# A graph layer's edge loop with fixed buffer addresses, and the first 25 nodes instead of 75 counted without gathers

**Trace summary.** How to read it: one execution, slowest core, us unless ns; L and a number is a source line. 1 busy time by engine, 2 the same in 40 slices (tenths; PEclk the granted TensorE clock), 3 DMA queues, 4 the chain that set the end, 5 groups by cost and what they waited for, 6 DMA issues and landing times.

```text
span 1701.8 us, 35416 instructions
## 1 busy us (share of the span) xinstructions
PE 1400.2 (82%) x5839; PEld 799.0 (47%) x5840; DVE 889.0 (52%) x2539; ACT 422.5 (25%) x1300; POOL 555.4 (33%) x600
## 2 busy tenths in 40 slices
PE   2778887888888788887888738998699979997998
PEld 1546643444444444444444415565344454445555
DVE  8566466666665565655555358943620150004666
ACT  2311122222223232232333212311100140014433
POOL 3210077777776565554555540000000000000000
PEclk7699999999999999999999969999799999999999
DMA  3410044444443343332333320000000000001000
GB/s 98 124 30 1 1 120 132 130 130 131 132 130 108 103 115 103 102 96 83 98 97 94 87 56 1 1 0 28 2 0 0 0 0 0 0 0 49 13 24 25
DMA packets 41688, 103.94 MB, mean 61 GB/s; under 512 B 10754, under 2 KB 23945, under 8 KB 41565
## 3 DMA queue, kind: packets, MB, share of 16 engines
q0 software_dynamic: 25776, 86.40, 18.6%
q1 hardware_dynamic: 15789, 16.15, 3.3%
HBM read 96.75 MB, written 5.76 MB: 60 GB/s over the span
## 4 chain that ended last, share of the span: by engine, by line
PE 37%; issue 33%; DVE 11%; DMA 8%; POOL 3%; DVEq 3%; ACTq 2%; ACT 2%; POOLq 0%; SPq 0%
DMA mid<-h_table,slots 7%; PE bank L1552 7%; PE bank L1547 6%; PE bank L1825 3%; PE bank L1615 3%; PE bank L1627 3%; DVE mid L808 3%; POOL mid L501 3%; PE bank L1708 3%; PE bank L1579 2%; DVE low L898 2%; DVE low L895 2%; PE bank L1698 2%; DVEq L808 1%; PE bank L1806 1%
## 5 line engine op out<-in xcount | busy, mean ns | idle before, releaser
L501 POOL DMA_INDIRECT mid<-h_table,slots x527 | 505.1, 958 | 424.7 <-ACT slots L1196 316.5
L1552 PE MATMUL bank<-mid,rows 128*100 x1324 | 405.8, 388 | 0.0
L808 DVE TENSOR_SCALAR mid<-rows,low 128x500 uint16 x662 | 245.4, 371 | 239.3 <-PE bank L1547 180.6
L1547 PE MATMUL bank<-mid 128*128 x662 | 253.2, 382 | 138.5 <-DVE mid L808 80.9
L1779 PE MATMUL bank<-adj,mid 125*128 (+1 forms) x1200 | 257.3, 376 | 10.4 <-DVE mid L978 9.8
L811 DVE SCALAR_TENSOR_TENSOR rows<-node_no,dst_of,low 128x100 f32 (+1 forms) x662 | 212.6, 321 | 65.1 <-PE bank L1552 58.7
L1547 PEld LDWEIGHTS bank<-mid 128*128 x662 | 63.7, 96 | 329.4 <-issue 322.7
L1552 PEld LDWEIGHTS bank<-mid,rows 128*100 128x100 f32 x1324 | 178.8, 166 | 41.8 <-issue 5.5
L1779 PEld LDWEIGHTS bank<-adj,mid 125*128 (+1 forms) x1200 | 116.8, 97 | 150.4 <-DVE mid L978 10.1
L1196 ACT ACTIVATE slots<-src_of (+1 forms) x527 | 107.9, 205 | 319.7 <-PE bank L1552 202.5
L484 POOL TENSOR_TENSOR rstd<-veps,half 125x4 f32 (+1 forms) x20 | 20.4, 1018 | 324.5 <-DVE veps L595 324.5
(11 more groups left out here) (295 smaller groups left out, 1614.5 us busy)
## 6 DMA issues: line engine op xcount, KB each, us to landing
mid<-h_table,slots POOLq DMA_INDIRECT x527, 2.9
h_table<-adj SPq DMA_DIRECT2D x5, 560.0 KB
X<-in_x SPq DMA_DIRECT2D x5, 448.0 KB
out_dram<-X SPq DMA_DIRECT2D x5, 448.0 KB
mid<-in_L_ffn_w SPq DMA_DIRECT2D x2, 1024.0 KB
rows<-in_L_gnn_basis SPq DMA_DIRECT2D x1, 1024.0 KB
adj<-in_L_ffn_eW SPq DMA_DIRECT2D x1, 512.0 KB
adj<-in_L_ffn_eb SPq DMA_DIRECT2D x1, 500.0 KB
```

Of the source, the lines that this page charges most:

```text
L501: pool.indirect_dma_start(ring[:, u, :], None, h_table, bass.IndirectOffsetOnAxis(slots[:, u:u + 1], 0)).then_inc(gathered[u], 16)
L808: nc.vector.tensor_scalar(hot_key[:, bass.ds(at + u, 1), :].rearrange("p a n -> p (a n)"), key_win[:, deep, :], key_of[:, c], None, ALU.is ...
L1547: mm(bank[deep][:, 0:KEYS], ring16[:, at, 2 * D:2 * ROW].rearrange("p a n -> p (a n)"), hot_key[:, bass.ds(key_at + u, 1), :].rearrange("p ...
L1552: mm(bank[3 + deep][0:BW, 0:D], hot_rel[:, u, :], ring[:, at, 0:D].rearrange("p a n -> p (a n)"), start=new and u == 0, stop=True, skip_gr ...
```

**Starting point.**

| what | us |
|---|---|
| median of 3 runs | 1701.94 |
| the profiled execution, its own time | 1703.46 |
| its span | 1701.8 |
| TensorE busy in the span | 1400.2 (82%) |
| VectorE busy | 889.0 (52%) |
| GpSimd busy | 555.4 (33%) |
| 527 gathers (L501) | 505.1, mean 958 ns |
| 662 visits, key product (L1547) | 253.2, mean 382 ns |
| 662 visits, feature product (L1552), two records each | 405.8, mean 388 ns |
| 200 records of the counts' products (L1627), 100 to 230 us | 44.4, mean 380 ns |

**Task.**

```python
# setup: dst = sorted(int(2500 * uniform(80000) ** 2)), src uniform, 8 edge types, 4 bases
def _L0_gnn_ref(x, src, dst, etypes, basis, comp, loop_weight, bias_param):
    W = jnp.einsum('rb,bio->rio', comp, basis)
    H = jnp.einsum('ni,rio->nro', x, W)
    msg = H[src, etypes]
    agg = jax.ops.segment_sum(msg, dst, num_segments=N_NODES)
    out = agg + x @ loop_weight + bias_param
    return out
...
x = x + _L0_gnn_ref(_layernorm(x), src, dst, edge_type_8, ...)
x = x + _L0_ffn_ref(_layernorm(x), ...)
x = x + _L1_gnn_ref(_layernorm(x), edge_index, ...)   # aggregates over the same edges
x = x + _L1_ffn_ref(_layernorm(x), ...)
```

**Change tried.**

- `FG` goes from 3 to 1: 25 nodes are counted without gathers, in 5 small groups, and 99 groups are gathered.
- The counts' products with rows and bases, and VectorE's reduction of the counts, are issued behind the first gathered groups, one after each, in bank 7. There are now two sets of them.
- A pair of visits reads its one-hot matrices at fixed buffers: buffers 0 and 1 for a group's first pair, 2 and 3 for every later pair. `hot_rel` has 4 buffers instead of 2. For a pair in buffers 2 and 3, VectorE waits until the pair before has been multiplied; before, it could write a key matrix four visits ahead.
- VectorE writes both key matrices and then both relation matrices; TensorE waits for the whole pair, and issues both key products and then both feature products.
- The ring's address is a byte offset kept in a register, and the loop's register is the ring's position.
- The groups' words are read five at a time, once for each tile of 125 nodes, instead of one by one.

The diff, cut to its core (memory layout, and widths of a last set that is only partly filled, are left out):

```diff
-FG = 3
+FG = 1
 HGP, HSL = 5, 3
 HGN = FG * GP // HGP
-HBN = HGN // HSL
+HBN = -(-HGN // HSL)
 HBW = HSL * HGP
+HW = [min(HSL, HGN - b * HSL) * HGP for b in range(HBN)]
...
-        ring16 = mid.anew().take(RING * ROW, P, BF16).rearrange("p (u n) -> p u n", u=RING)
+        ring_bytes = mid.anew().take(RING * ROW, P, U8)
...
-        hot_rel = rows.take(2 * BW).rearrange("p (u n) -> p u n", u=2)
+        hot_rel = rows.take(KBUF * BW).rearrange("p (u n) -> p u n", u=KBUF)
...
+        def tile_words(engine, g):
+
+            _, words = nc.values_load_multi_w_load_instructions(visit[0:1, bass.ds(g + VOFF, JT)], engines=[engine.engine],
+                                                                min_val=VISIT_MIN, max_val=VISIT_MAX)
+            return words
...
             for h in range(HGN):
@@ -792,24 +799,22 @@
                 end = known(dve, to_reg, first + (v >> 13), 5, PRE + CH)
                 with dve.Fori(first, end, 2) as c:
                     head_hots(h, c)
-                if h % HSL == 0 and h:
-                    head_counts(h // HSL - 1)
-            head_counts(HBN - 1)
             dve.reg_mov(made, 0)
             dve.wait_ge(weight_ok, SETS)
 
-            def hots(g, col, deep):
+            def hots(g, col, deep, base):
 
                 n = dve.snap(made, min_val=0, max_val=NGRP * PAD)
-                at = dve.snap((n >> 1) % 2 * 2, min_val=0, max_val=KBUF - 2)
+                behind = base + 1
+                for u in range(2):
+                    dve.wait_ge(key_used, n + (u + behind))
+                    nc.vector.tensor_scalar(hot_key[:, base + u, :], key_win[:, deep, :],
+                                            key_of[:, bass.ds(col + u, 1)], None, ALU.is_equal).then_inc(key_hot, 1)
                 for u in range(2):
                     c = bass.ds(col + u, 1)
-                    dve.wait_ge(key_used, n + (u + 1))
-                    nc.vector.tensor_scalar(hot_key[:, bass.ds(at + u, 1), :].rearrange("p a n -> p (a n)"), key_win[:, deep, :],
-                                            key_of[:, c], None, ALU.is_equal).then_inc(key_hot, 1)
-                    dve.wait_ge(used, n + (u + RING - 1))
+                    dve.wait_ge(used, n + (u + behind + RING - KBUF))
                     nc.vector.scalar_tensor_tensor(
-                        out=hot_rel[:, u, :].rearrange("p (b n) -> p b n", b=NB),
+                        out=hot_rel[:, base + u, :].rearrange("p (b n) -> p b n", b=NB),
                         in0=node_no[:, bass.ds(g * GP, GP)].unsqueeze(1).to_broadcast([P, NB, GP]), scalar=dst_of[:, c],
                         in1=weight[:, :, c].to_broadcast([P, NB, GP]), op0=ALU.is_equal, op1=ALU.mult).then_inc(rel_hot, 1)
                 dve.reg_add(made, made, 2)
...
-            def hot_lane(at, tile, lane, deep):
+            def hot_lane(at, tile, lane, deep, v):
                 g = at + lane
-                v = dve.snap(ahead, min_val=VISIT_MIN, max_val=VISIT_MAX)
                 first = known(dve, from_reg, v & (FIRSTS - 1), 1, PRE + CH - 4)
                 end = known(dve, to_reg, first + (v >> 13), 5, PRE + CH)
                 dve.wait_ge(win_ok, g + 1)
                 dve.sem_inc(dve_passed, 1)
-                hots(g, first, deep)
-                look_ahead(g + 1)
+                hots(g, first, deep, 0)
                 with dve.Fori(first + 2, end, 2) as c:
-                    hots(g, c, deep)
+                    hots(g, c, deep, 2)
                 nc.vector.tensor_scalar(key_win[:, deep, :], key_win[:, deep, :], float(DEEP * KEYS), None, ALU.add).then_inc(win_ok, 1)
                 if lane % JT == 1 and not (isinstance(tile, int) and lane < 2 * JT):
                     add_sum(tile + (lane // JT - 2))
 
-            look_ahead(FG)
-            for lane in range(FG, HEAD):
-                hot_lane(0, 0, lane, lane % DEEP)
+            for lane in range(HEAD):
+                if lane % JT == 0:
+                    words = tile_words(dve, lane)
+                if lane >= FG:
+                    hot_lane(0, 0, lane, (lane - FG) % DEEP, words[lane % JT])
+                    if lane - FG < HBN:
+                        head_counts(lane - FG)
             with dve.Fori(0, BODIES) as i:
                 for lane in range(BODY):
-                    hot_lane(i * BODY + HEAD, i * BODY_TILES + HEAD_TILES, lane, (HEAD + lane) % DEEP)
+                    if lane % JT == 0:
+                        words = tile_words(dve, i * BODY + (HEAD + lane))
+                    hot_lane(i * BODY + HEAD, i * BODY_TILES + HEAD_TILES, lane, (HEAD + lane - FG) % DEEP, words[lane % JT])
...
@@ -1248,6 +1252,8 @@
                 else:
                     evict_turned(at, tile, lane - 1)
                 evict(at, tile, lane, deep)
+                if isinstance(tile, int) and lane - FG < 2 * HBN:
+                    (head_rows, head_bases)[(lane - FG) % 2]((lane - FG) // 2)
                 feed_rest()
                 feed_most(at + (lane + AHEAD))
...
             for h in range(HGN):
                 head_evict(h)
-                b = h // HSL - 1
-                if b >= 0 and h % HSL == 0:
-                    head_rows(b)
-                if b >= 0 and h % HSL == 1:
-                    head_bases(b)
                 if h == HSL:
                     act.wait_ge(x0_t, 1)
                     nc.scalar.activation(sums[0][:, :, NB, :], bank[6][:, 2 * P:2 * P + KD * TP].rearrange("p (k n) -> p k n", k=KD),
                                          ACT.Copy).then_inc(xn_ok, 1)
-            head_rows(HBN - 1)
-            head_bases(HBN - 1)
             feed_rest()
...
-            back, ahead, to_reg = (pe.alloc_register(n) for n in ("back", "ahead", "to"))
-
-            def two_visits(g, deep, new=False):
-
-                n = pe.snap(summed, min_val=0, max_val=NGRP * PAD)
-                i = pe.snap(landed, min_val=RING - 4, max_val=RING + NGRP * PAD)
-                key_at = pe.snap((n >> 1) % 2 * 2, min_val=0, max_val=KBUF - 2)
+            back, to_reg = (pe.alloc_register(n) for n in ("back", "to"))
+
+            def pair_of_visits(g, deep, i, base, new=False):
+
+                pe.reg_add(summed, summed, 2)
+                n = pe.snap(summed, min_val=2, max_val=NGRP * PAD)
+                pe.wait_ge(landed_ok, i + 2)
+                at = [pe.snap(i % RING * (4 * ROW), min_val=0, max_val=4 * (RING - 1) * ROW)]
+                pe.wait_ge(key_hot, n)
+                at.append(pe.snap((i + 1) % RING * (4 * ROW), min_val=0, max_val=4 * (RING - 1) * ROW))
+                if new:
+                    pe.wait_ge(a_ev, g + 1)
                 for u in range(2):
-                    at = bass.ds(pe.snap((i + u) % RING, min_val=0, max_val=RING - 1), 1)
-                    pe.wait_ge(landed_ok, i + (u + 1))
-                    pe.wait_ge(key_hot, n + (u + 1))
-                    if new and u == 0:
-                        pe.wait_ge(a_ev, g + 1)
-                    mm(bank[deep][:, 0:KEYS], ring16[:, at, 2 * D:2 * ROW].rearrange("p a n -> p (a n)"), hot_key[:, bass.ds(key_at + u, 1), :].rearrange("p a n -> p (a n)"),
+                    mm(bank[deep][:, 0:KEYS], ring_bytes[:, bass.ds(at[u] + 4 * D, 2 * P)].bitcast(BF16), hot_key[:, base + u, :],
                        start=new and u == 0, stop=True, skip_group_check=True).then_inc(key_used, 1)
-                    if new and u == 0:
-                        pe.wait_ge(z_ev, g + 1)
-                    pe.wait_ge(rel_hot, n + (u + 1))
-                    mm(bank[3 + deep][0:BW, 0:D], hot_rel[:, u, :], ring[:, at, 0:D].rearrange("p a n -> p (a n)"),
+                pe.wait_ge(rel_hot, n)
+                if new:
+                    pe.wait_ge(z_ev, g + 1)
+                for u in range(2):
+                    mm(bank[3 + deep][0:BW, 0:D], hot_rel[:, base + u, :], ring_bytes[:, bass.ds(at[u], 4 * D)].bitcast(F32),
                        start=new and u == 0, stop=True, skip_group_check=True).then_inc(used, 1)
-                pe.reg_add(summed, summed, 2)
-                pe.reg_add(landed, landed, 2)
 
             def turn_sums(g, deep, t=None):
 
...
-            def group(at, tile, lane, deep):
+            def group(at, tile, lane, deep, v):
                 g = at + lane
                 head = isinstance(tile, int)
-                v = pe.snap(ahead, min_val=VISIT_MIN, max_val=VISIT_MAX)
                 visits = known(pe, to_reg, v >> 13, 4, PRE + CH)
                 pe.reg_sub(back, landed, (v >> 10) & (BEHINDS - 1))
                 pe.reg_alu(landed, back, RING - 4, ALU.max)
-                two_visits(g, deep, True)
-                look_ahead(g + 1)
-                with pe.Fori(2, visits, 2):
-                    two_visits(g, deep)
+                i = pe.snap(landed, min_val=RING - 4, max_val=RING + NGRP * PAD)
+                pair_of_visits(g, deep, i, 0, True)
+                pe.reg_add(landed, landed, visits)
```

(99 more changed lines are left out.)

**Effect.** Change in run time: -2.3%.

The changed kernel takes 1662.62 us (median of 4 runs, 1661.57 to 1663.84) against 1701.33 us before: ratio 0.977, 95% interval 0.9753 to 0.9787. It is 39 us faster. About 103 us had been forecast, and the time lies 2.6 us above the stated range.

The account below looks back on a forecast made before the run. The prediction took GpSimd's gathers to bound the early loop and the round between VectorE and TensorE the late loop. It summed 1702 - 28 - 75 to about 1599 us, 8 times in 10 between 1550 and 1660.

Parts of the forecast that it names:

- The loop starts 90 us earlier: Start of the gathered loop: shorter count and products moved behind the first gathered groups start it near 122, not 212.
- 46 more gathers at 1.25 us, and 5 us for two moved products: 62 us: Early loop, bound by GpSimd's gathers: 5856 edges of 50 nodes become gathers costing 57 us; moved products add perhaps 5.
- Net of that stage 28 us: Counting without gathers and early loop: the 90 us earlier start, less added gathers and moved products, saves 28 us.
- The late loop gains 75 us: Late loop, bound by the VectorE-TensorE round: about 6 us a group instead of 7.1, 75 us less.
- The base: Late loop before the change: 7.1 us a group, from 485 us for some 68 groups after 500 us.
- the third of the three reasons: Late loop: one read for five groups, counted among the causes of about 6 us a group instead of 7.1.
- The way to slower: Late loop, buffers 2 and 3: 1.2 us more in each of 68 groups loses 82 us, ending near 1756; slower 0.08.

**Why the prediction was right in its direction and wrong in its size.**

The main cause of the measured 39 us is twofold, and a third part works against it. The shorter count starts the gathered loop earlier and is worth 23 us by itself (1683.0 us, ratio 0.9863, with the old pair and single reads). The new pair is worth 61 us more (1623.0 us, ratio 0.9507, with single reads). The reads of five words, added to that, take some 45 us back (0.977 against 0.9507), which leaves 39. These figures are differences of ratios times the time before; by the medians they are 22, 60 and 40 us (1662.6 against 1623.0 for the read). The changed kernel ran in an earlier set than the other three, and the kernel before took 1701.3 us there and 1704.8 us beside the others, so the read's cost is known to some 5 us.

- *The loop starts 90 us earlier.* Right in kind, a little large: the first key product moved from 212.4 to 131.6 us, which is 81.
- *46 more gathers at 1.25 us, and 5 us for two moved products: 62 us.* The sum was right, its two terms were not measured apart: the first group that both kernels gather is evicted 19.4 us earlier, so 61.4 of the 81 us went into the two groups that are new to the loop. GpSimd did 40 gathers in 50 us there, as before.
- *Net of that stage 28 us.* About right: the shorter count alone, with the old pair and single reads, measured 23 us.
- *The late loop gains 75 us, from 7.1 to 6 us a group, by more relation buffers, fewer register operations and one read for five groups.* This is the step that failed. From the first common group to the last eviction the change gained 27.7 us. Two things were wrong in it. The base was too high: between the evictions of gathered groups 33 and 97 (nodes 25 to 49 are group 1) the kernel before took 6.51 us a group (535.8 to 952.2 us), not 7.1; 71 groups and not 68 are evicted after 500 us, the last at 964 us. Over 68 groups that is 40 of the 75 us. And the third of the three reasons has the wrong sign. A read of five words lasts 1.2 us and five register steps, on VectorE's and TensorE's sequencers alike, just where a tile begins and neither engine has work queued to fill the time; TensorE stands still for 2.1 to 2.6 us in most tiles. Between the same groups the changed kernel took 6.23 us a group, which is another 16 us short over 68 groups; with single reads, mostly hidden behind a group's first pair, it took 5.64, better than the forecast 6.
- *The clock was not in the sum.* Of the 16 stops of TensorE of over 2 us in the changed kernel's loop, 10 are followed, 2.5 to 3.6 us after they begin, by a stretch at half the granted clock (1.2 instead of 2.4 GHz). The loop has 11 such stretches, the first of them at its very start; with single reads it has 4. Over the same 48 late groups (from 41 to 89) TensorE's busy sum is 264.0 us against 253.3 with single reads for the same matmuls, so 10.7 of the 28.9 us lost there go with the slower clock, and 18.2 are idle time. How much of the longer busy sum a faster clock alone would give back was not tried by itself. The Trainium skill, page "TensorE: Matmul & The Clock Gate", section "Terms", puts the penalty of slowed time at that time multiplied by the share of the clock that is lost; with 27.3 us at half clock in these groups against 3.4, that is an estimate of 12 us, and the trace's 10.7 agrees.
- *The gathers after the last group were not in the sum.* In this kernel gathers are issued in full laps of 17, 34 laps (578) instead of 31 (527): 51 more, not 46. After the last eviction 13 start instead of 8, so the last one starts 17.0 us behind it instead of 10.5. The chain of work that ended last runs through these gathers, and the time from the last one's start to the end is 727 us in both kernels: 6.5 us lost.
- *The way to slower, that buffers 2 and 3 make VectorE wait for the pair before, at 1.2 us more in each late group.* It did not come: a late group got shorter, and over the same 48 groups VectorE's wait for earlier key products fell from 79.0 us to 54.2. When the key matrices alone turned through four buffers again, by addresses in a register, the kernel took 1696.9 us (ratio 0.9946), 34.3 us more than with the tight buffers. The wait for the earlier key products shrank by another 20.4 us over the 48 groups, and that for the earlier feature products, whose matrices kept their fixed buffers, grew by 27.5. Room for both without register addresses was not tried.

The same read of five words changed nothing measurable in the old pair (0.9885 against 0.9863, intervals overlapping). There TensorE idled 53.8 us in the 48 groups with single reads and 44.7 with five-word reads, and was busy 8.5 us longer at a granted clock of 0.94 against 0.99, which took back what the idle time saved. In the new pair TensorE idled only 14.5 us with single reads and 32.7 with the reads of five. How the 61 us of the new pair divide between its order, its fixed addresses and its two more relation buffers stays open; only the key matrices' buffers were turned by themselves, beside the read of five.

**What to carry to other kernels.**

A batch of small reads pays only if it is clearly cheaper per item or finds a better place to hide: here five words took 1.2 us where one took 0.30, and moving them to a point where no work was queued turned a nearly hidden cost into a stop of over 2 us for two engines. Place register reads right behind the issue of a long burst of work, one at a time, and look for the stop by the idle time in front of the first instruction after them. When a change bundles a count, a loop form and a read, run the read and the loop form apart: one part's loss hid about half of the other parts' gain.

**What the runs showed of the hardware.**

- A load of one word into a register took 0.30 us on TensorE's and VectorE's sequencers, one of five words 1.19 to 1.23 us. The Trainium skill, page "DMA: Bandwidth & Descriptors", section "Latency and other measured facts" gives a floor of about 600 ns for a `tensor_load`. The 100 single loads of TensorE here took 296 to 323 ns, about half of that, so for these loads the measurement decides.
- In the changed kernel's loop TensorE stopped 16 times for over 2 us (14 times for 2.1 to 2.6 us, and for 6.5 and 6.6), and 10 of these stops were followed by a stretch at half the granted clock. It began 2.5 to 3.6 us after the stop's start: within 1.5 us of the next matmul in the shorter stops, inside the stop in the two long ones. Six short stops had none. With single reads the same loop had two stops over 2 us (3.6 and 3.3), and both were followed by one.
- An indirect gather of 128 rows held GpSimd for about 0.95 us (median 949 ns of 578), and 0.30 us passed to the next where nothing was waited for; the early loop's 40 gathers in 50 us are this pace.
